# A three-stage sequence block: weight tiles, first rows and the last batch put in another order

### Which function is being tuned?

```python
h = s4d_kernel(log_dt, x, B, inv_A_real, A_imag, 1024)   # 2*Re(sum over n of C*exp(dtA*l)): 16 x 128 x 1024
a = layernorm(h)
q, k, v = rotary(a @ wq.T), rotary(a @ wk.T), a @ wv.T    # 32 heads of 32, positions = 128
p = softmax(where(causal, q @ k.T / sqrt(32), -1e30))
h = h + (p @ v) @ wo.T
b = layernorm(h)
scale = max(abs(b), axis=1) / 127
q8 = clip(round(b / scale), -127, 127)
return h + (q8 @ qweight_t) * scale * wscale + bias       # qweight_t int8, 1024 x 1024
```

### What was edited?

The sums of the value and the output matrix are all made before step 0. The value matrix is scaled before the first step's products on VectorE; its tiles 0 to 2 are split before step 0, 3 to 5 in step 0, 6 and 7 in step 1; the other tiles go two to a step. GpSimd takes the low half of the rows ahead of the low halves of the weights, and ScalarE the weight tiles of a step between the two halves of the values. In the second stage, the last values (`LAST_ROWS`) come ahead of the first queries; VectorE takes the first half of the feed-forward product ahead of the maxima of wave 4; and the last batch has an order of its own on every engine, written out call by call. The core of the diff:

```diff
-            EARLY_ABS = NA + STAGES
-            ABS_AT = {0: (13, 14), 1: (15,), 2: (16, 17), 3: (18, 19), 4: (20, 21), 5: (22, 23),
+            EARLY_ABS = 2 * NA
+            ABS_AT = {2: (16, 17), 3: (18, 19), 4: (20, 21), 5: (22, 23),
                       7: (24, 25), 8: (26, 27), 9: (28, 29), 10: (30, 31)}
-            HALVES_AT = {1: (0, 1, 2, 3), 2: (4, 5, 6, 7), 8: (8, 9), 9: (10, 11), 10: (12, 13), 11: (14, 15),
-                         12: (16,), 13: (17, 18), 14: (19, 20), 15: (21, 22, 23)}
-            SCALED_AT = {0: V, 2: O, 7: K, 11: Q}
+            FIRST_HALVES = (0, 1, 2)
+            HALVES_AT = {0: (3, 4, 5), 1: (6, 7), 8: (8, 9), 9: (10, 11), 10: (12, 13), 11: (14, 15),
+                         12: (16, 17), 13: (18, 19), 14: (20, 21), 15: (22, 23)}
+            SCALED_AT = {0: O, 7: K, 11: Q}
...
+                lows(FIRST_HALVES)
                 for q in range(NCH):
-                    tiles = HALVES_AT.get(q, ())
-                    ahead = 1 if q > 2 else len(tiles)
                     if q >= 2:
                         inverse_root(pool, q - 2, 0)
-                    lows(tiles[:ahead])
-                    if q >= 2:
                         rows_low(pool, q - 2, rows_of(q - 2), xs_rows)
-                    lows(tiles[ahead:])
+                    lows(HALVES_AT.get(q, ()))
...
                 step_tables(0)
                 block_tables(0)
+                scale(V)
...
-                absolutes(range(4, EARLY_ABS))
+                absolutes(range(4, NA + STAGES))
                 copied(0)
                 copied(1)
+                absolutes(range(NA + STAGES, EARLY_ABS))
+                highs(FIRST_HALVES)
                 for q in range(NCH):
-                    tiles, sums = HALVES_AT.get(q, ()), ABS_AT.get(q, ())
-                    ahead = 1 if q > 2 else len(tiles)
-                    highs(tiles[:ahead])
+                    tiles = HALVES_AT.get(q, ())
+                    if q >= 2:
+                        rows_high(act, q - 2, rows_of(q - 2), xs_rows)
                     if q == 3:
                         act.wait_ge(ones_set, 1)
-                    if q >= 2:
-                        rows_high(act, q - 2, rows_of(q - 2), xs_rows)
                     if q >= 3:
                         values_high(act, q - 3, 0)
-                    absolutes(sums[:1])
+                    if q:
+                        highs(tiles)
                     if q >= 3:
                         values_high(act, q - 3, 1)
                     evacuate(2 * q)
@@ -737,8 +737,9 @@
                     evacuate(2 * q + 1)
                     if q % CP == 0 and q // CP + 1 < PARTS:
                         sines(q // CP + 1)
-                    highs(tiles[ahead:])
-                    absolutes(sums[1:])
+                    if q == 0:
+                        highs(tiles)
+                    absolutes(ABS_AT.get(q, ()))
...
+                    if w == 4 and i >= 2:
+                        ffn_out(i - 2, 0)
                     maxima(i, w)
...
-                        ffn_out(i - 2, 0)
                         ffn_out(i - 2, 1)
...
-            normalise(LAST, 5)
+            residual_normed(LAST - 2)
+            row_largest(LAST - 2)
+            keys_rotated(LAST, 1)
+            maxima(LAST, 0)
+            normalise(LAST - 1, 5)
+            maxima(LAST, 1)
+            normalise(LAST - 1, 6)
+            quantise(LAST - 2)
+            maxima(LAST, 2)
+            maxima(LAST, 3)
+            normalise(LAST - 1, 7)
+            maxima(LAST, 4)
+            normalise(LAST, 0)
+            maxima(LAST, 5)
+            ffn_out(LAST - 2, 0)
+            normalise(LAST, 1)
+            maxima(LAST, 6)
+            ffn_out(LAST - 2, 1)
+            maxima(LAST, 7)
+            normalise(LAST, 2)
+            normalise(LAST, 3)
+            residual(LAST - 1, 0)
+            normalise(LAST, 4)
+            residual(LAST - 1, 1)
+            for w in range(5, WAVES):
+                normalise(LAST, w)
             residual_normed(LAST - 1)
-            normalise(LAST, 6)
             row_largest(LAST - 1)
-            normalise(LAST, 7)
             quantise(LAST - 1)
...
+            first, second = range(4), range(4, NA)
+            scores(LAST, 0)
             for w in range(5, WAVES):
-                weigh(LAST, w)
-            for part in range(2):
-                pe.wait_ge(o_turned[part], 16 * NB)
-                for hf in range(2):
-                    pe.wait_ge(op_taken, 2 * (LAST - 1) + hf + 1)
-                    product(pe, O, hf, 1 - hf, lambda k: ot[:, k // 4, 0, k % 4], lambda k: ot[:, k // 4, 1, k % 4], op_full,
-                            range(4 * part, 4 * part + 4))
+                weigh(LAST - 1, w)
+            weigh(LAST, 0)
+            scores(LAST, 1)
+            pe.wait_ge(k_rot, 2 * NB)
+            ffn(LAST - 2, 0)
+            weigh(LAST, 1)
+            pe.wait_ge(op_taken, 2 * (LAST - 2) + 2)
+            ffn(LAST - 2, 1)
+            pe.wait_ge(f_taken, 2 * (LAST - 2) + 1)
+            projected(LAST - 1, 0, first)
+            weigh(LAST, 2)
+            projected(LAST - 1, 0, second)
+            weigh(LAST, 3)
+            pe.wait_ge(f_taken, 2 * (LAST - 2) + 2)
+            projected(LAST - 1, 1, first)
+            weigh(LAST, 4)
+            projected(LAST - 1, 1, second)
+            weigh(LAST, 5)
+            weigh(LAST, 6)
+            pe.wait_ge(op_taken, 2 * (LAST - 1) + 1)
+            projected(LAST, 0, first)
+            weigh(LAST, 7)
+            pe.wait_ge(op_taken, 2 * (LAST - 1) + 2)
+            projected(LAST, 1, first)
+            for hf in range(2):
+                projected(LAST, hf, second)
             for hf in FFN_ORDER[LAST - 1]:
```

More of the change, by code:

```diff
@@ L944, in _ @@
                 sp.dma_start(words, w8.rearrange("(k p) n -> p k n", p=P)[:, 4 * n:4 * n + 4]).then_inc(w8_in, 16)
+            store_values(sp, NEXT_LAST)
             load_out(W_OUT[0:2])
-            store_values(sp, NEXT_LAST)
+            store_values(sp, LAST_ROWS)
             queries_turned(0, 0)
-            load_out(W_OUT[2:4])
+            for hf in range(2):
+                load_values(0, hf)
             keys_turned(0, 0)
             normed_turned(1)
-            store_values(sp, LAST_ROWS)
-            for hf in range(2):
-                load_values(0, hf)
             queries_turned(0, 1)
-            for i in range(NB):
+            load_out(W_OUT[2:4])
+            for i in range(LAST):
                 for w in range(WAVES):
@@ L965, in _ @@
                             quantised_turned(i - 2)
-                        if i < LAST:
-                            queries_turned(i + 1, 0)
+                        queries_turned(i + 1, 0)
                     if w == 2:
@@ L971, in _ @@
                             load_values(i, 1)
-                        if i < LAST:
-                            keys_turned(i + 1, 0)
-                    if w == 3 and i < LAST:
+                        keys_turned(i + 1, 0)
+                    if w == 3:
                         queries_turned(i + 1, 1)
                     if w == 5:
-                        if i < LAST:
-                            load_values(i + 1, 0)
+                        load_values(i + 1, 0)
                         if i >= 2:
                             store(i - 2)
-                        if i + 2 < NB:
+                        if i + 2 <= LAST:
                             normed_turned(i + 2)
@@ L989, in _ @@
                         sp.dma_start(bia[:], bias.rearrange("(o n) -> o n", o=1).to_broadcast([P, L])).then_inc(rows_in, 16)
+            probabilities_turned(LAST, 0)
+            keys_turned(LAST, 1)
+            probabilities_turned(LAST, 1)
+            quantised_turned(LAST - 2)
+            outputs_turned(LAST - 1, 1)
+            probabilities_turned(LAST, 2)
+            load_values(LAST, 1)
+            for w in range(3, 6):
+                probabilities_turned(LAST, w)
+            store(LAST - 2)
+            for w in range(6, WAVES):
+                probabilities_turned(LAST, w)
+            load_residual(LAST)
+            outputs_turned(LAST, 0)
             outputs_turned(LAST, 1)
@@ L1048, in _ @@
                         add_bias(i - 2)
-                    if w == 4 and i < LAST:
+                    if w == 4:
                         queries_low(i + 1, 1)
@@ L1053, in _ @@
                     probabilities_low(i, w)
-                    if w == 1 and i < LAST:
+                    if w == 1:
                         queries_low(i + 1, 0)
@@ L1057, in _ @@
                         outputs_low(i - 1, 1)
-                    if w == 2 and i < LAST:
+                    if w == 2:
                         keys_low(i + 1, 0)
@@ L1061, in _ @@
                         outputs_low(i, 0)
+            probabilities_low(LAST, 0)
+            keys_low(LAST, 1)
+            for w in (1, 2):
+                probabilities_low(LAST, w)
```

(102 more changed lines are left out.)

### What does the profiler show before the change?

One profiled execution on the slowest core, in us unless ns is written; L12 is line 12 of the kernel. 1 busy time (PEld: TensorE's weight loads), 2 busy tenths in 40 slices (PEclk: granted clock), 3 DMA queues, 4 the chain that ended last, 5 costly groups with the idle time before them and its releaser, 6 DMA issues.

```text
span 1042.0 us, 18973 instructions
## 1 busy us (share of the span) xinstructions
PE 897.4 (86%) x6976; PEld 458.9 (44%) x6976; DVE 735.8 (71%) x1398; ACT 493.1 (47%) x1053; POOL 472.7 (45%) x531
## 2 busy tenths in 40 slices
PE   1528999787968996999999999999999999999465
PEld 0225565445443443444454444444444444444232
DVE  7976987577652167577777877876876876877755
ACT  7572534553442266454554554554544545544420
POOL 3063323355444333454554554545545545545441
PEclk9867999899998998999999999999999999999788
DMA  9923665444655669887788799788788878977642
GB/s 341 359 61 103 202 191 166 142 140 124 190 160 149 187 157 180 170 145 155 145 158 163 130 162 171 128 162 158 148 153 164 147 145 165 144 152 152 125 109 51
DMA packets 370459, 165.50 MB, mean 159 GB/s; under 512 B 324160, under 2 KB 352576, under 8 KB 370368
## 3 DMA queue, kind: packets, MB, share of 16 engines
q1 hardware_dynamic: 370368, 164.30, 70.7%
HBM read 50.87 MB, written 33.69 MB: 81 GB/s over the span
## 4 chain that ended last, share of the span: by engine, by line
PE 58%; DVE 5%; DMA 2%; issue 2%; ACT 1%; POOL 1%; SPq 0%; ACTq 0%; DVEq 0%
PE pj L264 50%; PE pj L1387 3%; PE sc L1366 2%; DMA wt<-psp 1%; DVE negmax L1131 1%; DVE sc L1129 1%; PE ops L1376 1%; DVE tmp L1154 1%; PE ops L1378 1%; PE ops L1377 1%; ACT pr L1274 1%; DMA xs<-x_dram 0%; DMA x_dram<-qs 0%; DVE rden L1141 0%; DVE quant L1090 0%
## 5 line engine op out<-in xcount | busy, mean ns | idle before, releaser
L264 PE MATMUL pj<-wt,xt 128*128 128x512 f16 x1488 | 338.7, 385 | 13.8 <-DMA xt<-xs 8.4
L1012 POOL TENSOR_TENSOR psp<-pr,psp 128x512 f16<-128x512 f32 x128 | 153.1, 1196 | 225.0 <-ACT psp L1279 225.0
L1274 ACT ACTIVATE pr<-sc,negmax 128x128 f32<-128x128 f32 x512 | 145.8, 368 | 230.7 <-DVE negmax L1133 230.6
L264 PEld LDWEIGHTS pj<-wt,xt 128*128 128x128 f16 x1488 | 143.4, 99 | 184.9 <-issue 14.9
L264 PE MATMUL pj<-wt,ot 128*128 128x512 f16 x816 | 186.9, 383 | 13.4 <-DVE tmp L1154 13.4
L264 PE MATMUL pj<-wt,xs 128*128 128x512 f16 x768 | 172.8, 379 | 3.4 <-DMA xs<-x_dram 3.4
L264 PEld LDWEIGHTS pj<-wt,ot 128*128 128x128 f16 x816 | 76.9, 98 | 108.0 <-DVE tmp L1154 19.8
L1012 POOL TENSOR_TENSOR qs<-qr,qs 128x512 f16<-128x512 f32 x64 | 80.0, 1250 | 94.9 <-ACT qs L1267 79.6
L264 PEld LDWEIGHTS pj<-wt,xs 128*128 128x128 f16 x768 | 72.1, 97 | 86.0 <-issue 3.9
L458 POOL TENSOR_TENSOR wt<-wt 128x1024 f16<-128x1024 f32 x24 | 53.0, 2216 | 97.2 <-ACT wt L688 97.0
L1109 DVE SCALAR_TENSOR_TENSOR qr<-pj,coef,sinp 128x256 f32<-128x256 f32 x64 | 30.8, 480 | 92.6 <-ACT sinp L1255 49.8
(11 more groups left out here) (161 smaller groups left out, 1332.1 us busy)
## 6 DMA issues: line engine op xcount, KB each, us to landing
kl<-k_dram SPq DMA_DIRECT2D x23, 512.0 KB, 3.4
k_dram<-kst SPq DMA_DIRECT2D x32, 256.0 KB, 3.4
x_dram<-xs SPq DMA_DIRECT2D x15, 512.0 KB, 3.6
vh_dram<-vh SPq DMA_DIRECT2D x16, 264.0 KB, 3.4
vh<-vh_dram SPq DMA_DIRECT2D x32, 132.0 KB, 2.6
wt<-in_L_attn_wv SPq DMA_DIRECT2D x8, 512.0 KB, 7.5
wt<-in_L_attn_wk SPq DMA_DIRECT2D x8, 512.0 KB, 15.1
wt<-in_L_attn_wq SPq DMA_DIRECT2D x8, 512.0 KB, 9.3
```

The costliest lines, as they stand in the source:

```text
L264: last = pe.matmul(pj[:, bank], a(k), wt[:, m, k, hf, part], start=(k, n) == (0, 0), stop=(k, n) == (NA - 1, 2))
L1012: pool.tensor_tensor(out_, full, high, ALU.subtract).then_inc(done, 1)
L1274: last = act.activation(pr[:, g % 2, j], sc[:, w % 4, j], ACT.Exp, bias=negmax[:, w, j:j + 1])
```

### What were the times without the change?

| | before |
|---|---|
| median of 3 runs | 1041.66 us (1041.09 to 1041.91) |
| profiled execution | 1043.89 us, span 1042.0 us |
| TensorE busy | 897.4 us (86%) |
| VectorE busy | 735.8 us (71%) |
| ScalarE, GpSimd busy | 493.1 us (47%), 472.7 us (45%) |
| TensorE busy, 50 to 75 us | 7.21 us at a granted clock of 0.70 |
| TensorE busy, 75 to 100 us | 18.99 us at 0.69 |
| TensorE busy, 975 to 1000 us | 18.11 us at 0.80 |
| low half of a weight tile, GpSimd | 2216 ns |

### Did it help?

New time over old: 0.9607, so faster.

The changed kernel takes 1000.67 us (median; 999.31 to 1001.14) against 1041.38 us beside it: 0.9607 of the time before, 95% interval 0.9593 to 0.962, so 40.7 us less.

The account below looks back on a forecast made before the run. It took TensorE as starved between 50 and 100 us, TensorE as the bound in the attention batches, and VectorE's order in the last batch; gains 3 + 4 + 6 + 6 = 19 us gave 1023 us, range 1012 to 1035.

Parts of the forecast that it names:

- The later steps: First stage after the opening: rows ahead of weights save one 2.2 us tile before the transposition; 4 of 8.4 us wait gained.
- The head: Opening, 50 to 100 us: first rows load 10 us sooner, step 2 products at about 74 us; 4 less 1, 3 us gained.
- The batches: Attention batches: first feed-forward half taken before wave 4's maxima; 6 us gained of TensorE's 13.4 us wait.
- The last batch: Final attention batch: maxima ahead of residuals, half the output product before wave 7; 6 us gained of a 10 us gap.
- The way to slower: Early weight tiles delay TensorE's start by 5 us, later maxima return the feed-forward gain: 1046 us; slower had chance 0.07.

### Why was the prediction wrong: right in its sign, half in its size?

**The main cause.** About half of the 40.7 us, 21 us by the traces, comes from the order inside steps 8 to 15 of the first stage, and there chiefly from one call on ScalarE: the second weight tile of a step was split after the evacuations, and is now split between the two halves of the values. Before, that tile's low half reached GpSimd late and stood in front of the inverse root that the next rows need; VectorE waited 28.8 us for that root in those steps, and TensorE 17.2 us for VectorE; after, the first wait is gone and the second is 0.4 us. With this one call moved in the kernel before, the time fell from 1042.1 to 1018.5 us; with it put back in the changed kernel, the time rose from 1000.7 to 1013.7 us and the wait for the root came back with 36.9 us. (That it gives 23 us on one side and 13 on the other goes with the rows' place on GpSimd: moved in the kernel before, the call also let VectorE's normalising of the rows collide with a GpSimd tile in three steps instead of six, and in the changed kernel, with the rows ahead of the tiles, there was no such collision to take away. This is read from the traces.)

**The later steps: predicted 4 us, by the rows' transposition.** This is the step that failed: these steps became 21 us shorter. The prediction looked at TensorE's wait for the turned rows, 8.4 us in all, and took the new place of the rows on GpSimd for the cause; for the move of the second tile on ScalarE its sum had no term. Of the 8.4 us only 4.0 lay in these steps, and 3.1 are left there. It did not follow the chain into GpSimd's program: there the tile that blocked was not the first of a step, between the root and the rows, but the second of the step before, ahead of the root, and the wait that ended last was VectorE's for the root. On TensorE's group that wait was in plain sight, as 45.8 us of the step products' idle time, put down to VectorE; the prediction used only one wait of it, 16.31 us. The rows ahead of the first tile are worth about 3 us, at the edge of the noise: with the first tile put back ahead of them the changed kernel took 1004.2 us, where it took 1000.7.

**The head: predicted 3 us, measured 5.6 us.** The reason failed, and that a gain came all the same is luck. The prediction had the first rows loaded 10 us sooner, their square root held by eight weight tiles on GpSimd, and the products of step 2 starting 4 us earlier; they start at 78.13 us, as before (78.11). The rows do arrive earlier and VectorE no longer waits 7.04 us for them, but the eight tiles on GpSimd now run beside VectorE's table work and stretch it: an operation of 0.69 us takes 2.50 us, and six that ran freely before take 8.5 us longer in all. The tiles were done at 69.7 us; the root waited for VectorE's statistics, until 71.64 us. What was won came afterwards: with the tiles done by 70 us the rows' low half is no longer late, the first values start 4.5 us earlier without a wait, and TensorE makes them in 10.53 us instead of 13.48, since its granted clock in that stretch is 1.00 of full speed instead of 0.78. With the head alone changed, the kernel before took 1035.9 us against 1042.1 us, 5.6 us less by the ratio of the runs.

**The batches: predicted 6 us, measured 13 us.** The mechanism was right: TensorE's output projection waited about 1 us in each batch for VectorE's first feed-forward half, 13.4 us in all. Only the size was off: the prediction took 6 of the 13.4 us without giving a reason, and feared that the later maxima would give them back. Nothing was given back. With that call alone moved, the kernel took 1028.05 us against 1040.98 us, and the wait fell to 0.1 us. The weighing that needs wave 4 comes three waves later in TensorE's program, so the maxima had room.

**The last batch: predicted 6 us, measured none.** With the last batch in the loop's order the changed kernel took 1001.7 us, where it took 1000.7: the same within the noise. The gap of 10 us ahead of the final output product, of which the prediction took 6, shrank to 6.5 us (953.7 to 960.2 us), but the product is now made in three pieces, with another wait of 3.0 us ahead of its second half, and its matmuls take 15.1 us where they took 12.1: right behind the first wait the granted clock is 0.50 of full speed. That first half waits 5.9 us for its transposed operand, which stands behind wave 7's probabilities on the queue of transpositions, and the weighing of wave 7 stands behind that product in TensorE's program. That these two orders are the cause is read from the chain of waits; no run took them apart.

**The way to slower** (tiles ahead of the evacuations and of the first root, 1046 us) was half real: the evacuation of step 1 came 3.9 us later (67.09 us against 63.24), but it cost nothing, since VectorE wasn't waiting for it. The later maxima, the other half, gave nothing back.

The parts add up: by their ratios the moved tile 22.7 us, the feed-forward half 13.8, the head 5.6 and the last batch nothing make 42 us, against 40.9 us by the ratio of the whole. That they agree so well is in part luck: the moved tile is worth only 13 us when it is put back in the changed kernel, the rows' place on GpSimd (about 3 us) isn't in this sum, and the start of the second stage (0.6 us by the traces) was not run alone.

### What carries over to other kernels?

When a wait on the busiest engine is put down to a second engine, ask what that one waited for, and then what stood ahead of it in the third engine's program: here background work for later sat in front of a 2 us chain that the next step needed, only because its input came late. Give background work to an in-order engine when its input is already there, behind the step's urgent chain and early enough to be done before the next one. And a wait of a saturated engine that one moved call removes may be counted in full if the work pushed back has a consumer several waves away.

### What did the runs show of the hardware?

GpSimd's work holds VectorE up: some of VectorE's operations take three to five times as long beside a GpSimd tile. VectorE's normalising of the rows (L205) takes 0.81 us alone and 2.58 to 2.60 us when GpSimd begins a tile just before it; before the change this was so in six of the steps 8 to 15, with the rows ahead of the tiles in none. Part of the stretch then falls on VectorE's table work (at 199.80 us after, an operation of 0.42 us takes 2.24), and VectorE's busy time in the whole kernel is 736.6 us after, where it was 735.8. In the head the same holds for table work. In the kernel before, with GpSimd idle, two operations on 512 columns took (timeline):

```profile
43.14 0.43 DVE L489 TENSOR_SCALAR wt<-wt 128x512 f32<-128x512 f32 x1
43.60 0.69 DVE L481 SCALAR_TENSOR_TENSOR wt<-wt 128x512 f32<-128x512 f32 x1
```

and in the changed kernel, beside GpSimd's three tiles from 43.25 to 50.19 us:

```profile
45.96 2.24 DVE L487 TENSOR_SCALAR wt<-wt 128x512 f32<-128x512 f32 x1
48.23 2.50 DVE L479 SCALAR_TENSOR_TENSOR wt<-wt 128x512 f32<-128x512 f32 x1
```

Operations that read one operand from PSUM kept their 1.21 us beside GpSimd's tiles (57.50 us, in the same kernel). The page "SBUF — State Buffer" of the Trainium skill (section "Who interferes with whom") says that GpSimd and VectorE share one pair of SBUF ports, held exclusively for a whole instruction by whichever starts first, against VectorE operations with two SBUF inputs or in a two-port mode. The trace agrees: each of the operations named here is 1.8 us longer, about what was left of a 2.1 to 2.3 us tile.

TensorE's clock is the other one: in the last batch TensorE was busy for 15.3 of 16 us at a granted clock of 0.99 (938 to 954 us), then waited 5.9 us, and the next 12 matmuls of 512 columns took 5.28 us, 440 ns each, at a granted clock of 0.50, where 48 of the first values took 219 ns each at 1.00. That is the lower of its two levels, 1.2 instead of 2.4 GHz, and here it was paid just behind a wait.
